# Row maxima carried inside the score product, and a masked layer that transposes its scores: four cross-attention layers on one core

## What was changed

The stacks get 17 rows more (96 to 112). On the query side they hold a one and the two bf16 parts of the maxima of 8 heads, which ScalarE copies there from the turned maxima (`keep_maxima`), repeated for each head. On the key side they hold the key bias and, for each head, ones in the two rows that belong to it (`pick_maxima`, set on VectorE a few times). One product of 113 rows then takes the place of the products with 97 rows and with `select`. The maxima of unit n+1 are turned in slot n, behind the values of n-1, and no longer at the start of slot n+1; the order of the uses of `ps_d` becomes outputs n-2, values n-1, maxima n+1.

In layer 1 there is no second score product, no mask product and no turned maximum. VectorE's masked maximum writes the masked scores out as f32 (`z_half`) instead of into a spare tile; GpSimd subtracts the maxima from the first half of them, ScalarE from the second half (negated, undone by the exponential's scale), and TensorE transposes the eight 128x128 blocks into `ps_b` (`turn_scores`). The split of the mask into two parts is gone.

```diff
 for n in range(-1, N + 2):
     att_uses += [("OT", n - 2)] if n >= 2 else []
     att_uses += [("PV", n - 1)] if 1 <= n <= N else []
+    att_uses += [("MT", n + 1)] if n + 1 < N and not is_masked(n + 1) else []
...
 # TensorE
 def scores_less_maxima(n):
     pe.wait_ge(mt_out.sem, mt_out.at(n))
     for f in range(2):
...
-        if layer.float_mask:
-            for j, m in enumerate((mask_hi[s], mask_lo[s])):
-                nc.tensor.matmul(d[:], m[:, b, :], repeat(ident_r[:], 4), start=j == 0, stop=False,
-                                 skip_group_check=True)
         for j in range(4):
             u, k = (j, f) if layer.key_tiles == 2 else (4 * f + j, 0)
             to = d[:, j * T:(j + 1) * T]
-            nc.tensor.matmul(to, k_stack(i)[0:ROWS, k, (h0 + u) // layer.group, cut],
-                             q_stack(i)[0:ROWS, h0 + u, cut], start=not layer.float_mask, stop=False,
-                             skip_group_check=layer.float_mask)
-            last = nc.tensor.matmul(to, select[:, u, :], m_rows[:, n % 2, :], start=False, stop=True,
-                                    skip_group_check=layer.float_mask)
+            last = nc.tensor.matmul(to, k_stack(i)[0:MAX_ROWS, k, h0 + u, cut],
+                                    q_stack(i)[0:MAX_ROWS, h0 + u, cut])
         last.then_inc(*b_full.rise((n, f)))
+
+def turn_scores(n):
+    for f in range(2):
+        if n >= 1:
+            pe.wait_ge(b_out.sem, b_out.at((n - 1, f)))
+        pe.wait_ge(z_less[f].sem, z_less[f].at(n))
+        for j in range(4):
+            last = nc.tensor.transpose(ps_b[f][:, j * T:(j + 1) * T],
+                                       z_half(n, f)[:, j * T:(j + 1) * T], ident[:])
+        last.then_inc(*b_full.rise((n, f)))
...
+turn_maxima(0)
 for n in range(N + 2):
-    if n < N:
-        turn_maxima(n)
     if n + 1 < N:
         for f in range(2):
             scores_for_maxima(n + 1, f)
     if n < N:
         for key in beside[n, 0]:
             side_step(key)
-        scores_less_maxima(n)
+        if is_masked(n):
+            turn_scores(n)
+        else:
+            scores_less_maxima(n)
     if n >= 2:
         turn_outputs(n - 2)
     if 1 <= n <= N:
         weighted_values(n - 1)
+    if n + 1 < N and not is_masked(n + 1):
+        turn_maxima(n + 1)
     if n < N:
         for key in beside[n, 1]:
             side_step(key)
...
 # ScalarE
+def maxima_less_scores(n):
+    act.wait_ge(a_out.sem, a_out.at((n, 1)))
+    for j in range(4):
+        z = z_half(n, 1)[:, j * T:(j + 1) * T]
+        last = nc.scalar.activation(z, z, ACT.Identity, scale=-1.0, bias=m_neg[:, n % 2, 4 + j:5 + j])
+    last.then_inc(*z_less[1].rise(n))
+
+def keep_maxima(n):
+    act.wait_ge(mt_full.sem, mt_full.at(n))
+    i, b, h0 = units[n]
+    U, rows_n = layer_of(i).unit, MAX_ROWS - PR
+    of = att_bank(("MT", n))[0:rows_n, 0:64].bitcast(BF16)
+    nc.scalar.activation(q_stack(i)[PR:MAX_ROWS, h0:h0 + U, b * T:b * T + T],
+                         of.unsqueeze(1).broadcast_to([rows_n, U, T]), ACT.Copy).then_inc(*mt_out.rise(n))
...
     if n < N:
-        act.wait_ge(mt_full.sem, mt_full.at(n))
-        nc.scalar.activation(m_rows[:, n % 2, :], att_bank(("MT", n))[:, 0:64].bitcast(BF16),
-                             ACT.Copy).then_inc(*mt_out.rise(n))
         for key in beside[n, 0]:
             side_step(key)
...
             # the copy of the values' product of n-1, then:
+    if is_masked(n + 1):
+        maxima_less_scores(n + 1)
+    elif n + 1 < N:
+        keep_maxima(n + 1)
     if n < N:
         for key in beside[n, 1]:
             side_step(key)
...
 # VectorE, layer 1
-        nc.vector.tensor_tensor_reduce(out=junk[:, u * T:(u + 1) * T], ..., accum_out=m_neg[:, p, u:u + 1])
+        nc.vector.tensor_tensor_reduce(out=z_half(n, f)[:, j * T:(j + 1) * T], ..., accum_out=m_neg[:, p, u:u + 1])
-        nc.vector.tensor_scalar(m_parts[:, p, 0:U], m_neg[:, p, 0:U], -1.0, None, ALU.mult)
-        nc.vector.scalar_tensor_tensor(out=m_parts[:, p, 8:8 + U], ...)
...
 # GpSimd, at the start of slot n for unit n+1
+def scores_less_maxima(n):
+    pool.wait_ge(a_out.sem, a_out.at((n, 0)))
+    z = z_half(n, 0).rearrange("p (h k) -> p h k", h=4)
+    nc.gpsimd.tensor_tensor(out=z, in0=z, in1=m_neg[:, n % 2, 0:4].unsqueeze(2).broadcast_to(
+        [128, 4, T]), op=ALU.subtract).then_inc(*z_less[0].rise(n))
```

More of the change, by code:

```diff
@@ L20 @@
 PR = 96
-ROWS = 97
+ROWS, MAX_ROWS = 97, 113
 Q_SLOTS = ((0, 0, 3), (0, 3, 2), (0, 5, 1))
@@ L221, in xattn_program @@
         mask_tok = [sb(f"mask_tok{s}", [128, G, T]) for s in range(2)]
-        MASK_COL = DT * (2 * D + 2 * LAYERS[1].kc)
-        mask_hi, mask_lo = ([t[:, MASK_COL + s * GT:MASK_COL + (s + 1) * GT].rearrange("p (b k) -> p b k", b=G)
-                             for s in range(2)] for t in w_small)
+        z_odd = sb("z_odd", [128, 512])
         x_tok = [sb(f"x_tok{s}", [128, G, D]) for s in range(2)]
@@ L238, in xattn_program @@
         m_parts = sb("m_parts", [128, 2, 128], BF16)
-        m_rows = sb("m_rows", [128, 2, 128], BF16)
         r_inv = sb("r_inv", [128, 2, 8])
@@ L245, in xattn_program @@
         minus_half = sb("minus_half", [128, G])
-        spare = sb("spare", [128, 1])
+        spare = sb("spare", [128, 2])
         act_spare = sb("act_spare", [128, 2])
         ident = sb("ident", [128, 128])
-        ident_r = sb("ident_r", [128, 128], F32R)
         ident_b = sb("ident_b", [128, 128], BF16)
-        select = sb("select", [128, 8, 128], BF16)
         rows = {("L0", x): sb(f"row_{x}", [128, D]) for x in ("v", "o", "m")}
@@ L299, in xattn_program, with is_masked @@
         temp_of = {key: n for n, key in enumerate(temps)}
+        def is_masked(n):
+            return 0 <= n < N and layer_of(units[n][0]).float_mask
         att_uses = []
-        for n in range(N + 2):
-            att_uses += [("MT", n)] if n < N else []
+        for n in range(-1, N + 2):
             att_uses += [("OT", n - 2)] if n >= 2 else []
             att_uses += [("PV", n - 1)] if 1 <= n <= N else []
+            att_uses += [("MT", n + 1)] if n + 1 < N and not is_masked(n + 1) else []
         att_use_of = {key: n for n, key in enumerate(att_uses)}
@@ L347, in xattn_program @@
         const_ready = signal("const_ready")
-        const_ready.plan(["eye_b", "eye_r", "select", "mask_f", "count", "bias0", "bias1", "inverse", "ok", "factors"])
+        const_ready.plan(["eye_b", "mask_f", "count", "bias0", "bias1", "inverse", "ok", "factors"])
         cleared = signal("cleared")
-        cleared.plan(["no_max", "v0", "v1", "k0", "k1", "one0", "one1"])
+        cleared.plan(["no_max", "m_one", "v0", "v1", "one0", "one1", "k0", "k1"])
         tanh_ready = signal("tanh_ready")
@@ L383, in xattn_program @@
         mask_clamped = signal("mask_clamped")
-        mask_hi_ready = signal("mask_hi_ready")
-        mask_lo_ready = signal("mask_lo_ready")
+        z_less = [signal(f"z_less{f}") for f in range(2)]
+        bias_cleared = signal("bias_cleared")
         s_full = signal("s_full")
@@ L426, in xattn_program @@
             mask_loaded[i % 2].plan([i])
-        for g in (mask_clamped, mask_hi_ready, mask_lo_ready, gamma_done, y_scaled):
+        for g in (mask_clamped, gamma_done, y_scaled):
             g.plan(masked)
+        for g in z_less:
+            g.plan([n for n in range(N) if is_masked(n)])
+        bias_cleared.plan(range(2))
         x_loaded.plan(range(ITERS))
@@ L447, in xattn_program @@
             g.plan(halves)
-        for g in (m_ready, mt_full, mt_out, pv_full, pv_out, ot_full, ot_out):
+        for g in (m_ready, mt_full, mt_out):
+            g.plan([n for n in range(N) if not is_masked(n)])
+        for g in (pv_full, pv_out, ot_full, ot_out):
             g.plan(range(N))
@@ L471, in value_columns, with z_half @@
                 "p (g h e) -> p g h e", g=n, e=layer.head + 1)
+        def z_half(n, f):
+            if n % 2:
+                return z_odd[:] if f else flat(c_tok[:])
+            return f32(stacks[units[n][0] % 2][:, (40 + 4 * f) * GT:(44 + 4 * f) * GT])
         def stationary_values(i, block, h):
@@ L625, in stack_keys @@
                             sp.wait_ge(bias_stored.sem, bias_stored.at("ok"))
+                        if i < 2:
+                            sp.wait_ge(cleared.sem, cleared.at(f"k{i}"))
                         row = bias_dram[1 if layer.key_tiles == 2 else 0, g * GT:(g + 1) * GT]
@@ L844, in scores_for_maxima @@
                         pe.wait_ge(k_stacked[s].sem, k_stacked[s].at(last_key_load(i)))
-                        if layer.float_mask:
-                            pe.wait_ge(mask_lo_ready.sem, mask_lo_ready.at(i))
+                        if i - GROUPS in masked and i < 2 * GROUPS + 2:
+                            pe.wait_ge(bias_cleared.sem, bias_cleared.at(s))
                         if i < 2:
-                            pe.wait_ge(cleared.sem, cleared.at("one1"))
```

(77 more changed lines are left out.)

## The computation

```python
# layers 0, 2, 3 (16 heads of 16): the mask is one boolean per key
scores = jnp.einsum('bhqd,bhkd->bhqk', q, k) * scale
scores = jnp.where(mask, scores, mask_value)
attn = jax.nn.softmax(scores, axis=-1)
out = jnp.einsum('bhqk,bhkd->bhqd', attn, v)
...
# layer 1 (32 query heads of 8, 8 key heads): the mask is a float for each query and key
scores = jnp.einsum('bkgld,bksd->bkgls', q, k) * scale
scores = scores + encoder_attention_mask[:, :, None, :, :]
attn = jax.nn.softmax(scores, axis=-1)
```

## Where the time went without the edit

| | |
|---|---|
| median of 3 runs | 1323.05 us |
| the profiled execution's own time | 1330.59 us |
| its span in the profile | 1328.8 us |
| TensorE busy | 1047.9 us (79%), 11808 matmuls |
| VectorE busy | 789.8 us (59%) |
| ScalarE busy | 563.0 us (42%) |
| GpSimd busy | 420.5 us (32%) |
| mean granted TensorE clock | 0.922 |
| chain that ended last, share by engine | PE 57%; DVE 15%; ACT 10%; issue 6%; DMA 6%; ACTq 3%; POOL 3% |
| ScalarE `m_rows` copies (line 1109) | 192, 276 ns each |
| ScalarE exponentials of 128x512 (line 1115) | 384, 597 ns each |

### Profiler output for the unedited kernel

How to read it: one execution, slowest core, us unless ns; L and a number is a source line. 1 busy time by engine, 2 the same in 40 slices (tenths; PEclk the granted TensorE clock), 3 DMA queues, 4 the chain that set the end, 5 groups by cost and what they waited for, 6 DMA issues and landing times.

```text
span 1328.8 us, 30648 instructions
## 1 busy us (share of the span) xinstructions
PE 1047.9 (79%) x11808; PEld 884.9 (67%) x11808; DVE 789.8 (59%) x2974; ACT 563.0 (42%) x1291; POOL 420.5 (32%) x379
## 2 busy tenths in 40 slices
PE   2366877877789886887888866888988888889886
PEld 1355766766767765665666655677877777778775
DVE  3655555455456655556557654666566666556763
ACT  2043544344443533433334443445445545544542
POOL 1134434343322313213213322333323333442420
PEclk9578989999899988988889988899999999999997
DMA  3587234523343141452253366516525441446871
GB/s 99 114 177 176 65 85 111 128 76 90 68 74 65 49 98 49 77 102 62 47 107 91 85 148 132 120 53 144 130 70 133 97 93 45 105 92 143 188 154 40
DMA packets 117550, 132.29 MB, mean 100 GB/s; under 512 B 15760, under 2 KB 103840, under 8 KB 111648
## 3 DMA queue, kind: packets, MB, share of 16 engines
q1 hardware_dynamic: 81424, 97.90, 33.0%
q10 hardware_dynamic: 35984, 32.44, 10.7%
HBM read 91.76 MB, written 38.54 MB: 98 GB/s over the span
## 4 chain that ended last, share of the span: by engine, by line
PE 57%; DVE 15%; ACT 10%; issue 6%; DMA 6%; ACTq 3%; POOL 3%; SPq 1%; DVEq 0%; POOLq 0%
PE ps_s L704 27%; PE ps_b L880 6%; PE ps_d L901 6%; PE ps_b L883 5%; PE ps_b L875 4%; PE ps_a L853 3%; DMA c_lo<-ct 3%; PE ps_s L718 3%; ACT parts L1013 3%; DVE m_neg L1341 2%; PE ps_d L911 2%; DVE t L1235 2%; ACT t L1029 2%; ACT t L960 2%; ACT L1034 2%
## 5 line engine op out<-in xcount | busy, mean ns | idle before, releaser
L1115 ACT ACTIVATE probs<-ps_b 128x512 f32<-128x512 f32 x384 | 216.7, 597 | 258.3 <-PE ps_b L883 257.4
L880 PE MATMUL ps_b<-stacks 97*128 97x128 bf16 x1536 | 223.6, 231 | 45.9 <-ACT m_rows L1109 45.8
L883 PE MATMUL ps_b<-m_rows,select 128*128 128x128 bf16 x1536 | 221.7, 230 | 0.0
L880 PEld LDWEIGHTS ps_b<-stacks 97*128 97x128 bf16 x1536 | 153.0, 103 | 99.4 <-ACT m_rows L1109 57.1
L1341 DVE TENSOR_REDUCE m_neg<-ps_a 128x4 f32<-128x512 f32 (+1 forms) x256 | 164.2, 683 | 43.6 <-PE ps_a L853 43.6
L1470 POOL TENSOR_TENSOR parts<-t,parts 128x512 bf16<-128x512 f32 x72 | 81.7, 1134 | 296.8 <-DVE parts L1245 296.8
L883 PEld LDWEIGHTS ps_b<-m_rows,select 128*128 128x128 bf16 x1536 | 159.2, 104 | 0.2
L901 PE MATMUL ps_d<-probs,values 128*32 128x128 f32 x3072 | 131.3, 292 | 0.0
L853 PE MATMUL ps_a<-stacks 97*128 97x128 bf16 (+1 forms) x1280 | 119.6, 233 | 5.1 <-DMA stacks<-key_bias 4.5
L1322 DVE CUSTOM_DVE_ANT_0 c_tok<-ps_a,mask_tok 128x128 bf16<-128x128 f32 x512 | 112.6, 285 | 0.0
L1109 ACT ACTIVATE m_rows<-ps_d 128x128 bf16<-128x128 bf16 x192 | 53.0, 276 | 131.9 <-PE ps_d L862 105.3
(11 more groups left out here) (176 smaller groups left out, 2734.7 us busy)
## 6 DMA issues: line engine op xcount, KB each, us to landing
q_parts<-parts SPq DMA_DIRECT2D x32, 384.0 KB, 2.8
k_parts<-parts SPq DMA_DIRECT2D x32, 384.0 KB, 2.8
stacks<-q_parts SPq DMA_DIRECT2D x32, 384.0 KB
stacks<-k_parts SPq DMA_DIRECT2D x96, 128.0 KB
stacks<-k_parts SPq DMA_DIRECT2D x32, 384.0 KB
stacks<-q_parts SPq DMA_DIRECT2D x32, 256.0 KB
x_in<-x_after ACTq DMA_DIRECT2D x24, 256.0 KB, 8.7
x_tok<-x_after ACTq DMA_DIRECT2D x24, 256.0 KB, 5.8
```

The source lines that it names most:

```text
L880: nc.tensor.matmul(to, k_stack(i)[0:ROWS, k, (h0 + u) // layer.group, cut], q_stack(i)[0:ROWS, h0 + u, cut], start=not layer.float_mask, s ...
L883: last = nc.tensor.matmul(to, select[:, u, :], m_rows[:, n % 2, :], start=False, stop=True, skip_group_check=layer.float_mask)
L1115: nc.scalar.activation(probs[:, (2 * n + f) % 4, :], ps_b[f][:], ACT.Exp).then_inc(*b_out.rise((n, f)))
```

## Timing with the edit

Run time went up by 6.3%.

The changed kernel takes 1410.55 us (median; 1402.03 to 1414.12) against 1325.34 us before (median of four runs, one more than on the page before): a ratio of 1.0627, 95% interval 1.0552 to 1.0702. It is 85 us slower; 1203 us were forecast. The profiled execution took 1414.12 us, its span 1412.3 us.

What follows compares the result with a forecast made beforehand. TensorE was taken as the limit in every layer. Savings of 160 us work, 60 us copy waits and 30 us already paid, less 90 us bank waits and 40 us taken back, gave 120 us less: 1203 us, 8 in 10 between 1140 and 1285.

Steps and rivals of the forecast that it cites:

- The turned maxima cost 0.7 us more in each of 128 units: TensorE, turned maxima behind the values' product: waiting for VectorE to read the shared bank was charged 90 us in all.
- 30 us already paid at the bank: TensorE's wait for VectorE at the outputs' bank: part of the existing 40.6 us, set against the 90 us charge.
- TensorE is the limit, so its work is time: Every layer: TensorE, busy 79% of the span and 57% of the wait chain, limits; about 160 us less work.
- The waits for the copied maxima mostly go: TensorE's waits of 45.8 and 25.1 us should mostly go, the copy having most of a slot; 60 us saved.
- ScalarE's wider copies are off the path: ScalarE: wider copies and subtractions add work off the path, with no time charged.
- Layer 1: 75 us of scores and 10 us of turned maxima less, up to 40 us taken back: Layer 1, TensorE: transposes replace second scores, 64 short transposes go; waits and a lower clock may take back 40 us.
- The strongest way to be slower: Turned maxima wait over 2 us for VectorE in all 128 units, GpSimd holds layer 1: 1350 us; slower by over 1%: 0.08.

## Afterwards

### Why the prediction was wrong

The main cause of the measured outcome is the early order on a shared bank. Turning the maxima of the next unit right behind the values' product makes TensorE stop, in 108 of 128 units, until VectorE has read the turned outputs out of the shared PSUM bank. These waits rose from 41 to 198 us, while the waits for the copied maxima fell only from 71 to 20 us. The order alone, put into the kernel before, made it 78 us slower in one run (1404.0 against 1326.1 us). With the old order put back, the changed kernel took 1328.8 us, level with before; with the early order kept and another bank for the turned maxima it took 1313.6 us.

So the order accounts for some 82 of the 208 us between the forecast 1203 us and the measured 1410.6 us. The other 126 us, from 1203 to 1328.8 us, are a second failure: what was taken off TensorE did not come back as time, and the wider copies were not free.

Point by point:

- **The turned maxima cost 0.7 us more in each of 128 units.** This is the step that made the kernel slower. The forecast charged 90 us for it and set against them 60 us of waits for the copies and 30 us already paid at the bank, so the new order came out at nothing; it cost 82 us. The mechanism was right and its size wrong: 198 us over 128 units is 1.55 us each. The 0.7 us came from one slot of layer 1, a layer that turns no maxima after the change. That slot already showed 1.31 us from the end of the values' product (603.55) to VectorE's end with the bank (604.86), and the forecast gives no reason for charging half. In a slot with little side work TensorE needs some 1.3 us from the start of the second scores to the end of the values' product (1167.19 to 1168.48 in a slot of layer 2 whose wait was 0.87 us), and VectorE 2.05 us from about the same moment (1167.17 to 1169.22) for the maxima, their split and the read of the outputs, which stand behind one another in its order. So the wait is there even without side work, at 0.86 us, in seven slots. In the other 101, in which VectorE had a side step as well, it was 1.90 us on average.
- **TensorE is the limit, so its work is time.** This step failed too. TensorE was busy 79% of the span, but second scores of 129 us busy time left (304 to 175 us; 150 us were forecast for them), and TensorE's total fell by 37 us. Without the second scores and the turned maxima (42.9 us before, 29.6 us after) the remaining 8288 instructions, as many as before, were busy for 806 us in place of 701 us. The mean granted clock was 0.84 where it had been 0.92, so more of the time was spent at 1.2 GHz in place of 2.4 GHz. The ratio of the two clocks alone would make 701 us some 770 us, an estimate; where the rest comes from no run shows. What TensorE did before the clock fell was less work and longer waits. Longer waits alone, with the early order in the kernel before, left the clock at 0.906; less work with the old order left it at 0.871. With the old order and every second score product of layers 0, 2 and 3 issued twice, 57 us of products cost some 14 us, and in layers 2 and 3 nothing. The Trainium skill says of this, in "TensorE: Matmul & The Clock Gate", section "What's actually happening", that "the default state is throttled, and activity releases the throttle"; layer 2 agrees, at 0.89 with the products once and 0.94 with them twice, layer 0 does not show it, with 0.87 both times.
- **The waits for the copied maxima mostly go.** Right: 71 us became 20 us. But they went because TensorE already stood idle for the maxima ahead of them: with the old order put back they were 87 us.
- **ScalarE's wider copies are off the path.** They were put at nothing, and that is only true while the early order hides them. The copy of 1024 columns took 1012 ns and of 512 columns 586 ns, where 128 had taken 276 ns. In the kernel before, with its late order, the wider copy alone raised the waits by 37 us and the time by 38 us. The Trainium skill, "ScalarE: Activation LUTs", section "What ACT_TABLE_LOAD costs", puts an instruction with immediate scale and bias at 186 ns and 0.833 ns a column, by which an estimate is 1039 and 613 ns; the trace agrees within 5%.
- **Layer 1: 75 us of scores and 10 us of turned maxima less, up to 40 us taken back.** About right. The second scores there fell by 65 us (152 to 87 us; some 1.36 us for the eight transposes of a unit against 1.2 us estimated), and the layer became 39 us shorter (387.5 to 348.8 us). GpSimd did not hold it: TensorE's waits there for its subtraction came to 0.5 us.
- **The strongest way to be slower** was named with its right wait and its right reason, VectorE's side work, at over 2 us a unit and 1350 us. 1.55 us were enough for 1410.6 us, because the gain that had to be overcome was far smaller than the 120 us of the sum.

With the late order the balance is even. By one profiled execution of each kernel, layer 1 is 38 us shorter than before and layers 0, 2 and 3 together 39 us longer; the wider copy alone, put into the kernel before, made these three 43 us longer. So the halved products gave back next to nothing there: 4 us by this difference, some 14 us by the run that issued them twice. The kernel with the late order measured 0.2% above the one before (interval -0.2% to +0.5%).

### What to carry to other kernels

Before an instruction is moved forward in an in-order queue, look up who still has to read the buffer that it writes, and where that read stands in the reader's own queue; here a step that had been hidden by side work met its wait in nearly every slot. Count from the start of the slot on both engines: an empty slot shows the wait that no side work hides (0.86 us here), and the reader's own side steps come on top of it (1.90 us on average where it had some). Ask too whether another buffer is free at that place: with another bank the early order cost nothing. And where TensorE waits often, price removed products by what they return at the clock that is then granted, by a run that issues them twice, not by their busy time.

### What the runs showed of the hardware

- Work added to TensorE was nearly free where the clock rose with it: in layer 2, 27 us of repeated products went with a rise of the granted clock from 0.89 to 0.94, 16 us less of other busy time and the same length (385.3 against 385.5 us). In layer 0, where the clock stayed at 0.87, 17 us of them made the layer 14 us longer.
- A ScalarE copy costs by its columns, not by its partitions: 1024 columns took 1012 ns on 17 partitions in the changed kernel and 1021 ns on 128 partitions where the wider copy alone was put in.
